# A four-layer graph network on one core: the diagonal of the adjacency as one strided operation, own terms between transposes, first gathers moved

## The chip, the cores and the metric

The kernel runs on one NeuronCore of one Trainium2 chip. The metric is the device time of one execution in microseconds (us); less is better. The core has five instruction streams that run side by side and meet only through semaphores: TensorE (PE, with its weight loads PEld), VectorE (DVE), ScalarE (ACT), GpSimd (POOL, which here issues the indirect DMAs) and SyncE (SP, which here issues the plain DMAs).

## The reference

Four graph layers on 4096 nodes with 128 features and one dense 0/1 adjacency with ones on its diagonal. Each layer has the form `x = x + layer(relu(layernorm(x)), adj)`. The change touches the last two:

```python
def _L2_gnn_ref(X, A, W, b):
    A_tilde = A + eye(n)                      # the diagonal becomes 2
    deg = clip(A_tilde.sum(axis=1), 1e-12, None)
    A_norm = deg[:, None] ** -0.5 * A_tilde * deg[None, :] ** -0.5
    return relu((A_norm @ X) @ W.T + b)

def _L3_gnn_ref(x, adj, kernels, att_kernels):   # H = 2 heads, F = 64
    conv = einsum('nd,hdf->hnf', x, kernels)
    a_self = einsum('hnf,hf->hn', conv, att_kernels[:, :F])
    a_neigh = einsum('hnf,hf->hn', conv, att_kernels[:, F:])
    scores = elu(a_self[:, :, None] + a_neigh[:, None, :])
    mask = exp(adj * -1e10) * -1e10              # 0 at an edge, -1e10 elsewhere
    p = softmax(scores + mask[None], axis=-1)
    return einsum('hnm,hmf->hnf', p, conv)       # heads side by side
```

## The kernel before

**Tiling.** The adjacency lives in SBUF as `adj8`, 128 partitions x 32 tiles x 4096 columns of one byte. Partition `p` of tile `t` is node `32p + t`, so the diagonal of tile `t` lies in the columns `32q + t`: 128 bytes, 32 bytes apart, in each tile. `T` is 32 tiles, `J` is 8 blocks of 512 nodes.

**What sets the order.** Every engine runs its own program in written order; nothing reorders work but the waits. `c.up` and `c.wait` are a running count that DVE keeps of its own results.

**End of the second layer.** DVE's last step there is `finish1`. POOL scatters 20 tiles of far rows to `attended_rows` (L685); SP waits for all of them (`far_put`) and then loads the whole of `x` back (L431, 2 MB). DVE waits for that load (`xr_in`, L1643) and starts the third layer with an addition (L1644).

**Third layer.** After layernorm and transposes, DVE adds the identity to the diagonal with 32 operations of 128x128, one for each tile (L1661). Only then it enters `dve_features`, which first raises `part3` (L551). ACT copies PE's features out of PSUM when `part3` allows (L542, L546), DVE splits each group of four tiles into three bf16 parts (L559 to L563), and after the eighth group PE aggregates with `adj8` (L572).

**Last layer.** DVE normalises block `j`, PE transposes it (L508), ACT stores it to `ht` (L518). PE then computes the heads' features and neighbour terms (L1113) and, after all of these, the own terms `s` (L1117, 32 products with two columns; the last raises `s_ps`). DVE subtracts the identity again (L1693, 32 operations), finds the range of the neighbour terms through a POOL reduction, writes 64 pieces of a one-byte indicator `ind` (L1719), and raises `ind` when all are written. PE counts with 1024 products `adj8 x ind` (L1128). From the counts DVE makes an upper bound for each row's score, rounds the own and neighbour terms into three bf16 parts (`cut`), PE turns them (L1133), ACT copies them (L900).

SP then stores these rows (`score_rows`, L443) and the own terms from `self_pair`, laid out as 128 partitions x 32 tiles x 2 heads (`self_terms`, L444), waits for the rows, and reads them back as `moving` and `fixed` (L448, L449, `rank_in`), on which PE's main loop waits (L1140). The main loop has 96 steps. From step 12 (`FIRST_STEP`) on, each step also carries one turn of far rows, which needs gathered table rows (POOL L708) and 20 gathered tiles of own terms (POOL L717, which waits for `self_out`). DVE clears `sum3` (L1759) after the rows are stored; POOL's first eight L708 gathers wait for that clearing.

## Time and profile before

| what | value |
|---|---|
| time, median of 3 runs | 2001.67 us (1999.88 to 2001.74) |
| the profiled execution: its own time | 2000.77 us |
| the profiled execution: its span in the trace | 1999.1 us |
| third layer, start of DVE's first operation to PE's first aggregate product | 1288.34 to 1352.34 us |
| last layer, PE's first transpose to its first product of the main loop | 1529.36 to 1659.79 us |
| main loop to the end | 1659.79 to 1999.1 us |

All trace times are microseconds from the span's start. A row of the timeline gives start, duration (of a merged run of operations, where xN follows), engine, line and operation, with the idle time before it and what ended it in brackets. PEclk is the granted TensorE clock: 0.50 is 1.2 GHz, 1.00 is 2.4 GHz. Lines are those of the kernel before unless said otherwise.

### The profile page before, as it was taken

How to read it: one execution, taken by the hardware profiler on the slowest of the kernel's cores; microseconds unless marked ns; L12 is line 12 of the kernel's file. 1: busy time of each engine (PE TensorE's matmuls, PEld its weight loads, DVE VectorE, ACT ScalarE, POOL GpSimd, SP SyncE). 2: the span in 40 equal slices, each digit the busy share in tenths (PEclk: the TensorE clock that was granted, in tenths of full speed). 3: DMA queues.
4: the chain of work that ended last, by engine and by line, in shares of the span. 5: the costliest groups of instructions: out<-in, count | busy, mean ns of one | idle time of the engine just before them, and what ended most of it. 6: DMA issues, size and time to landing. Idle time of an engine off the chain costs nothing.

```text
span 1999.1 us, 32178 instructions
## 1 busy us (share of the span) xinstructions
PE 1316.2 (66%) x8485; PEld 861.0 (43%) x8485; DVE 1460.5 (73%) x3624; ACT 681.2 (34%) x1335; POOL 845.9 (42%) x909
## 2 busy tenths in 40 slices
PE   4899972045556555553586766349998776777677
PEld 3566651034445444442464444245555771111111
DVE  5899992278888888876578788582226425999998
ACT  3666610000000000001467777230001105766776
POOL 0000004267767777730146665300001007777755
PEclk9899995555555555555799899659997797888899
DMA  4899921032221112232213222300000213222211
GB/s 129 288 318 331 322 48 46 8 86 50 49 47 48 50 50 50 50 35 81 65 33 69 47 58 40 108 1 1 1 1 0 93 4 18 40 44 53 45 46 41
DMA packets 127400, 144.54 MB, mean 72 GB/s; under 512 B 25106, under 2 KB 110387, under 8 KB 126905
## 3 DMA queue, kind: packets, MB, share of 16 engines
q1 hardware_dynamic: 101472, 93.08, 15.8%
q0 software_dynamic: 25824, 50.18, 12.0%
q8 instruction: 52, 0.85, 0.2%
q14 instruction: 52, 0.43, 0.1%
HBM read 125.52 MB, written 17.66 MB: 72 GB/s over the span
## 4 chain that ended last, share of the span: by engine, by line
PE 32%; DVE 23%; issue 19%; DMA 8%; POOL 8%; DVEq 8%; ACT 1%; SPq 1%; ACTq 0%; POOLq 0%
PE ps L977 9%; PE ps L572 9%; PE ps L1032 4%; POOL arena L653 3%; DVE arena L1764 3%; PE ps L1128 3%; DVEq L1427 3%; PE ps L992 3%; DVE arena L1810 3%; DMA arena<-unit_rows,arena 2%; DVE arena L1770 2%; DVE ps L1419 2%; POOL sorted_lists L610 2%; POOL small L717 1%; POOL attended_rows L685 1%
## 5 line engine op out<-in xcount | busy, mean ns | idle before, releaser
L1032 PE MATMUL ps<-ident_bf,arena 128*128 128x128 bf16 x2272 | 268.0, 312 | 251.1 <-DVE small L1419 217.0
L1032 PEld LDWEIGHTS ps<-ident_bf,arena 128*128 128x128 bf16 x2272 | 230.8, 146 | 288.5 <-DVE small L1419 253.9
L632 POOL DMA_INDIRECT arena<-v_table,index_now x320 | 306.5, 958 | 103.9 <-issue 64.9
L1153 PE MATMUL ps<-arena 128*65 128x512 f32 x384 | 210.4, 676 | 47.4 <-DVE arena L1770 47.2
L708 POOL DMA_INDIRECT arena<-head_rows,arena x144 | 178.0, 1236 | 131.0 <-DVE arena L1759 80.5
L977 PE MATMUL ps<-arena,adj 128*128 128x385 bf16 x1024 | 211.3, 329 | 9.8 <-DVEq L1210 9.8
L653 POOL DMA_INDIRECT arena<-unit_rows,arena x144 | 138.8, 964 | 127.0 <-DVE arena L1573 49.8
L1251 DVE MAX8 arena<-ps 128x8 f32<-128x512 f32 x256 | 176.5, 690 | 8.9 <-PE ps L992 6.1
L1419 DVE CUSTOM_DVE_ANT_0 ps<-arena,ps,small 128x2048 f32<-128x2048 f32 x71 | 167.2, 2354 | 17.1 <-issue 13.2
L572 PE MATMUL ps<-arena,adj 128*128 128x384 bf16 x1024 | 170.0, 328 | 6.8 <-DVEq L1673 6.8
L1419 DVE CUSTOM_DVE_ANT_0 ps<-arena,ps 128x2048 f32<-128x2048 f32 x71 | 163.0, 2296 | 14.9 <-PE ps L1032 8.4
L1074 PE MATMUL ps<-arena 128*128 128x129 f32 x768 | 116.4, 299 | 76.3 <-DVE arena L1525 76.3
L1074 PEld LDWEIGHTS ps<-arena 128*128 128x128 f32 x768 | 104.4, 206 | 138.3 <-DVE arena L1525 117.4
L768 ACT ACTIVATE adj<-arena 128x1024 f32 x120 | 126.8, 1057 | 74.8 <-DMA arena<-adj_t 74.8
L786 ACT ACTIVATE arena<-small x71 | 14.4, 203 | 352.7 <-DVE small L1419 352.7
L572 PEld LDWEIGHTS ps<-arena,adj 128*128 128x128 fp8e4 x1024 | 100.1, 98 | 76.6 <-issue 9.5
L591 POOL DMA_DIRECT2D v_table<-arena x32 | 17.5, 548 | 265.4 <-DVE arena L1228 265.4
L1764 DVE SCALAR_TENSOR_TENSOR arena<-arena,ps 128x1024 f32<-128x1024 f32 x96 | 116.1, 1211 | 15.4 <-ACT arena L906 15.4
L1430 DVE TENSOR_TENSOR arena<-arena 128x128 f32 x320 | 93.6, 293 | 41.1 <-DVE arena L1430 26.6
L1068 PE MATMUL ps<-arena 128*128 128x512 f32 x192 | 116.7, 695 | 2.8 <-DVE arena L1506 2.8
L1770 DVE SCALAR_TENSOR_TENSOR arena<-arena,adj 128x1024 f32<-128x1024 f32 x96 | 116.6, 1215 | 0.2
L910 ACT ACTIVATE arena<-arena,small 128x1024 f32<-128x1024 f32 x96 | 109.2, 1137 | 15.8 <-DVE arena L1764 15.8
(267 smaller groups left out, 2239.9 us busy)
## 6 DMA issues: line engine op xcount, KB each, us to landing
arena<-adj_t SPq DMA_DIRECT2D x128, 512.0 KB, 5.3
arena<-v_table,index_now POOLq DMA_INDIRECT x320, 2.6
x_rows<-arena SPq DMA_DIRECT2D x2, 2048.0 KB, 11.4
arena<-unit_rows,arena POOLq DMA_INDIRECT x144
arena<-head_rows,arena POOLq DMA_INDIRECT x144
head_rows<-arena SPq DMA_DIRECT2D x1, 2112.0 KB, 6.7
unit_rows<-arena SPq DMA_DIRECT2D x1, 2096.0 KB, 7.1
v_table<-arena POOLq DMA_DIRECT2D x32, 64.0 KB, 4.6
```

The source lines that it names most:

```text
L572: ins = nc.tensor.matmul(ps[:, u, 0:width], adj8[:, t, i * P:(i + 1) * P], src[:, t, 0:width], start=(t == 0), stop=(t == T - 1))
L632: pool.indirect_dma_start(gathered[:, s % SLOTS, :], None, table, bass.IndirectOffsetOnAxis(index_now[:, s:s + 1].bitcast(U32), 0)).then_i ...
L653: pool.indirect_dma_start(to, None, table, bass.IndirectOffsetOnAxis(index.bitcast(U32), 0)).then_inc(sem(landing), 16)
L708: pool.indirect_dma_start(landed[:, to, :], None, table3, bass.IndirectOffsetOnAxis(index.bitcast(U32), 0)).then_inc(sem(landing), 16)
L977: ins = nc.tensor.matmul(ps[:, i % 2, 0:3 * F + 1], adj8[:, t, i * P:(i + 1) * P], gs[:, t, 0:3 * F + 1], start=(t == 0), stop=(t == T - 1))
L1032: ins = nc.tensor.matmul(ps[:, 4 * half + t // 4, (t % 4) * P:(t % 4 + 1) * P], column[:, tt:tt + 1].to_broadcast([P, P]), ident_bf[:], st ...
L1074: ins = nc.tensor.matmul(sums1(b, s)[:, 0:F + 1], work[:, u, s * P:(s + 1) * P], hp[:, t, 0:F + 1], start=(first and s % 2 == 0), stop=(la ...
L1153: ins = nc.tensor.matmul(ps[0:FH + 1, 4 + b * 2 + h, :], cp[:, t, h, :], work3[w][:, h, :], start=(t == 0), stop=(t == T - 1))
L1251: nc.vector.max(slots[:, u, k * 8:(k + 1) * 8], ps[:, 4 + k % 4, :]).then_inc(sem("ranked"), 1)
L1419: nc.vector.tensor_tensor_reduce(shown, vt[:, half * HB:(half + 1) * HB], shown, 1.0, rowmax if half else 0.0, ALU.mult, ALU.max, row_top[ ...
L1764: nc.vector.scalar_tensor_tensor(w, w, 1.0, ps[:, u * 2:u * 2 + 2, :].rearrange("p h n -> p (h n)"), ALU.min, ALU.max).then_inc(sem("score ...
L1770: nc.vector.scalar_tensor_tensor(w, w, F32_MAX, adj.to_broadcast([P, HEADS, NB]), ALU.min, ALU.mult).then_inc(sem("prob3"), 1)
```

## The change

The changed kernel does these things.

- `diagonal()` describes tiles 0 to 30 as one operand of 128 x 31 x 128 bytes (step 4097 between tiles, 32 within one) and tile 31 as a second one. The identity is added and subtracted with these two operations in place of 32.
- The addition now stands at the end of the second layer, ahead of the wait for `xr_in`.
- In the last layer PE's transposes are written out, and the own terms of block `j - 2` follow the transposes of block `j`, ahead of the features (L1113).
- `ind` moves to other bytes of the arena, each tile raises the semaphore by one, and PE waits for tile `t` ahead of the product of tile `t` in the first count alone.
- The own terms go out through PE: two transposes of 128 x 32 into PSUM with the rows' products, an ACT copy to `self_rows` (32 partitions x 256 numbers), and a store whose pieces are 1 KB. `self_pair` and its copy go away. SP's store waits for this copy (`rowt` at 2).
- POOL's first eight gathers no longer wait for `sum3`.

```diff
-        ind = view(16384, 4096, FP8).rearrange("p (t k) -> p t k", k=P)
+        ind = view(60928, 4096, FP8).rearrange("p (t k) -> p t k", k=P)
-        self_pair = small[:, 128:192].rearrange("p (i h) -> p i h", h=HEADS)
+        self_rows = small[0:T, 128:384].rearrange("p (q h) -> p q h", h=HEADS)
+        def diagonal():
+            rows = adj8[:].rearrange("p t n -> p (t n)")[:, 0:(T - 1) * (N + 1)].rearrange("p (t c) -> p t c", c=N + 1)
+            most = rows[:, :, 0:N].rearrange("p t (q s) -> p t q s", s=T)[:, :, :, 0]
+            return ((most, ident[:].unsqueeze(1).to_broadcast([P, T - 1, P])),
+                    (spread(adj8[:, T - 1, :], T - 1), ident[:]))
...
             sp.dma_start(rows_dram.rearrange("r a h (i q) -> (a h i) r q", q=P), rowt).then_inc(sem("rows_out"), 16)
-            sp.dma_start(self_dram.rearrange("(i q) h -> q i h", q=P), self_pair).then_inc(sem("self_out"), 16)
+            sp.wait_ge(sem("rowt"), 2)
+            sp.dma_start(self_dram.rearrange("(i q) h -> i q h", q=P), self_rows).then_inc(sem("self_out"), 16)
...
-            pool.wait_ge(sem("sum3"), 1)
             for s in range(LAND // 2):
...
+            nc.scalar.activation(self_rows, ps[0:T, 6, 0:2 * P].rearrange("p (h q) -> p q h", h=HEADS), ACT.Copy
+                                 ).then_inc(sem("rowt"), 1)
...
-            pe_front(pe, 3, work)
+            pe.wait_ge(sem("att"), 1)
+            def self_terms(j):
+                pe.wait_ge(sem("ht"), j + 3 * (J + 2) + 3)
+                for i in range(j * (NB // P), (j + 1) * (NB // P)):
+                    ins = nc.tensor.matmul(ps[:, 4, 2 * i:2 * i + 2], ht[:, i * P:(i + 1) * P], s_col, start=True, stop=True)
+                return ins
+            pe.sem_inc(sem("yt"), 2)
+            for j in range(J):
+                pe.wait_ge(sem("y"), j + 3 * J + 1)
+                pe.wait_ge(sem("ht"), j + 3 * (J + 2) + 1)
+                for k in range(4):
+                    ins = nc.tensor.transpose(ps[:, j % 2, k * F:(k + 1) * F], work[:, j % 2, k * F:(k + 1) * F], ident[:])
+                ins.then_inc(sem("yt"), 1)
+                if j >= 2:
+                    self_terms(j - 2)
+            self_terms(J - 2)
+            self_terms(J - 1).then_inc(sem("s_ps"), 1)
...
-            for i in range(T):
-                ins = nc.tensor.matmul(ps[:, 4, 2 * i:2 * i + 2], ht[:, i * P:(i + 1) * P], s_col, start=True, stop=True)
-            ins.then_inc(sem("s_ps"), 1)
             pe.wait_ge(sem("cp"), 2 + T // 2)
-            pe.wait_ge(sem("ind"), 1)
...
                     for t in range(T):
+                        if i == 0:
+                            pe.wait_ge(sem("ind"), t + 1)
...
+            for h in range(HEADS):
+                ins = nc.tensor.transpose(ps[0:T, 6, h * P:(h + 1) * P], parts[:, h * T:(h + 1) * T], ident[:])
             ins.then_inc(sem("cols_ps"), 1)
...
+            for d, one in diagonal():
+                c.up(nc.vector.tensor_tensor(d, d, one, ALU.add, saturate=False))
             dve.wait_ge(sem("xr_in"), 64)
...
-            for t in range(T):
-                d = spread(adj8[:, t, :], t)
-                c.up(nc.vector.tensor_tensor(d, d, ident[:], ALU.add, saturate=False))
             dve_features(dve, c, 2, work, gs2)
...
             dve_front(dve, c, 3, xr, work)
-            for t in range(T):
-                d = spread(adj8[:, t, :], t)
-                c.up(nc.vector.tensor_tensor(d, d, ident[:], ALU.subtract, saturate=False))
+            for d, one in diagonal():
+                c.up(nc.vector.tensor_tensor(d, d, one, ALU.subtract, saturate=False))
...
-                    c.up(nc.vector.tensor_scalar(ind[:, t, :][:, h * GRID:(h + 1) * GRID], theta[:, h, :],
-                                                 tile(tneigh, t)[:, h:h + 1], None, ALU.is_le, saturate=False))
-            c.wait(dve)
-            nc.vector.memset(zero_col, 0.0).then_inc(sem("ind"), 1)
+                    ins = nc.vector.tensor_scalar(ind[:, t, :][:, h * GRID:(h + 1) * GRID], theta[:, h, :],
+                                                  tile(tneigh, t)[:, h:h + 1], None, ALU.is_le, saturate=False)
+                ins.then_inc(sem("ind"), 1)
...
-            c.up(nc.vector.tensor_copy(self_pair, part_self.rearrange("p h i -> p i h")))
```

On DVE, at the seam between the second and the third layer, before (the first rows are the end of `finish1`, L1636 is the loop over further blocks that is skipped here, L1644 opens the third layer):

```order
L1537 TENSOR_SCALAR late<-ps,small 128x128 x3
L1636 REGISTER_ALU
L1636 COMPARE_AND_BRANCH
L1635 UNCONDITIONAL_BRANCH
L1644 TENSOR_TENSOR arena<-arena 128x2560 [waits xr_in]
L479 BN_STATS small<-arena 128x6 [waits dve_chain]
```

and after, in the same place:

```order
L1564 TENSOR_SCALAR late<-ps,small 128x128 x3
L1663 REGISTER_ALU
L1663 COMPARE_AND_BRANCH
L1662 UNCONDITIONAL_BRANCH
L1671 TENSOR_TENSOR adj<-adj,ident 128x31x128
L1671 TENSOR_TENSOR adj<-adj,ident 128x128
L1673 TENSOR_TENSOR arena<-arena 128x2560 [waits xr_in]
L487 BN_STATS small<-arena 128x6 [waits dve_chain]
```

The two additions moved in ahead of the wait; the 32 additions that stood between DVE's reciprocals (L1655) and the features are gone from there.

On PE, in the last layer, at the transposes, before (a loop of two blocks, run four times, and then the features):

```order
L506 REGISTER_ALU [waits y]
L508 MATMUL ps<-ident,arena 128x128 [waits ht]
L508 MATMUL ps<-ident,arena 128x128 x3
L503 REGISTER_ALU
L503 COMPARE_AND_BRANCH
L1113 MATMUL ps<-late,arena 128x130 [waits cp,att,ht]
```

and after, from the transposes of the third block on (L1129 transposes, L1121 own terms):

```order
L1129 MATMUL ps<-ident,arena 128x128 [waits ht,y]
L1129 MATMUL ps<-ident,arena 128x128 x3
L1121 MATMUL ps<-small,arena 128x2 [waits ht]
L1121 MATMUL ps<-small,arena 128x2 x3
L1129 MATMUL ps<-ident,arena 128x128 [waits ht,y]
L1129 MATMUL ps<-ident,arena 128x128 x3
```

Four own-term products now stand between the transposes of one block and of the next.

On PE, at the end of the features and the start of the counts, before:

```order
L1113 MATMUL ps<-late,arena 128x130 [waits cp]
L1113 MATMUL ps<-late,arena 128x130
L1117 MATMUL ps<-small,arena 128x2 x32
L1128 MATMUL ps<-arena,adj 128x128 [waits ind,cp]
L1128 MATMUL ps<-arena,adj 128x128 x255
```

and after:

```order
L1140 MATMUL ps<-late,arena 128x130 [waits cp]
L1140 MATMUL ps<-late,arena 128x130
L1153 MATMUL ps<-arena,adj 128x128 [waits ind,cp]
L1153 MATMUL ps<-arena,adj 128x128 [waits ind] x31
L1153 MATMUL ps<-arena,adj 128x128 x224
```

The 32 own-term products left the stretch between features and counts, and each of the first 32 counting products has a wait of its own.

## Rows read from the trace of the kernel before

**Rows 1.** Chain of waits, last layer: start, length, what it went through.

```profile
1540.77 15.20 PE ps L1113 x64
1555.97 11.01 PE ps L1117 x64
1567.16 10.45 DVE arena L1719 x64
1577.87 59.50 PE ps L1128 x1024
1643.47 16.80 DMA self_terms<-small
```

**Rows 2.** Timeline of DVE, third layer: start, duration, line, operation, idle before.

```profile
1288.34 2.83 DVE L1644 TENSOR_TENSOR arena<-arena 128x2560 f32<-128x2560 f32 x1 [17.18 <-DMA arena<-attended_rows]
...
1316.39 17.39 DVE L1661 TENSOR_TENSOR adj<-adj,ident 128x128 fp8e4<-128x128 fp8e4 x31
1333.50 0.93 DVE L559 TENSOR_TENSOR arena<-arena 128x512 f32<-128x512 f32 x1
...
1350.15 0.69 DVE L563 TENSOR_TENSOR arena<-arena 128x512 f32 x1
```

**Rows 3.** Timeline of all engines, third layer: first products, first copy.

```profile
1316.35 3.71 PE L527 MATMUL ps<-late,arena 128*128 128x128 f32 x16 [1.92 <-ACTq L533]
...
1327.35 1.14 ACT L542 ACTIVATE arena<-ps,small 128x128 f32<-128x128 f32 x4 [11.93 <-DVEq L551]
```

**Rows 4.** Timeline of all engines, end of the second layer.

```profile
1266.72 0.68 DVE L1525 TENSOR_TENSOR arena<-arena,adj 128x512 f32<-128x512 f32 x1
1266.80 1.45 POOL L685 DMA_INDIRECT attended_rows<-arena,control  x1 [0.30 <-issue]
...
1271.10 0.97 POOL L685 DMA_INDIRECT attended_rows<-arena,control  x1 [0.30 <-issue]
...
1273.64 0.97 POOL L685 DMA_INDIRECT attended_rows<-arena,control  x1 [0.30 <-issue]
...
1277.18 1.02 SPq L431 DMA_DIRECT2D arena<-attended_rows  x1
```

**Rows 5.** Timeline of all engines, early main loop.

```profile
1666.30 1.22 DVE L1770 SCALAR_TENSOR_TENSOR arena<-arena,adj 128x1024 f32<-128x1024 f32 x1
1666.37 1.96 POOL L717 DMA_INDIRECT small<-self_terms,control  x1 [0.30 <-issue]
```

**Rows 6.** Busy time by stretch: PE, PEld, DVE, ACT, POOL (x), PEclk, DMA share, GB/s.

```profile
1529.00:1541.00 12.00, 9.12 (x33) 5.96 (x34) 10.94 (x34) 4.78 (x8) 2.21 (x2) 0.50 0.00 0
...
1562.00:1567.00 5.00, 4.96 (x24) 4.88 (x23) 0.00 (x0) 0.00 (x0) 0.00 (x0) 0.50 0.97 305
```

**Rows 7.** Timeline of DVE, last layer: subtraction, thresholds.

```profile
1538.64 18.11 DVE L1693 TENSOR_TENSOR adj<-adj,ident 128x128 fp8e4<-128x128 fp8e4 x32
...
1558.58 0.54 DVE L1712 TENSOR_SCALAR late<-grid,small 128x64 f32<-128x64 f32 x2
```

**Rows 8.** Timeline of SP: store of the rows, first read back.

```profile
1643.04 0.39 SPq L443 DMA_DIRECT2D score_rows<-arena  x1
1644.93 1.10 SPq L448 DMA_DIRECT2D arena<-score_rows  x1
```

**Rows 9.** Timeline of PE: first product of the main loop.

```profile
1659.79 1.03 PE L1140 MATMUL ps<-arena 6*128 6x512 bf16 x4 [17.31 <-DMA arena<-score_rows]
```

**Rows 10.** DMA issues of the whole span: count, size, median us to landing.

```profile
arena<-x_rows SPq DMA_DIRECT2D x3, 256.0 KB, 3.0
...
deg_rows<-small SPq DMA_DIRECT2D x1, 16.0 KB, 18.2
```

**Rows 11.** Timeline of POOL: first and last of 20 gathers of own terms.

```profile
1660.53 0.94 POOL L717 DMA_INDIRECT small<-self_terms,control  x1 [2.02 <-DMA self_terms<-small]
...
1695.64 0.94 POOL L717 DMA_INDIRECT small<-self_terms,control  x1 [0.30 <-issue]
```

**Rows 12.** Timeline of DVE: step 12 of the main loop.

```profile
1698.09 0.32 DVE L1792 TENSOR_TENSOR small<-arena,small 128x4 f32<-128x4 f32 x2 [6.07 <-DMA small<-self_terms,control]
```

More of the change, by code:

```diff
@@ L1103, in _ @@
                     pe_aggregate(pe, b * 2 + u, u, "2", gs2, 3 * F, b * 2 + u + 1)
-            pe_front(pe, 3, work)
+            pe.wait_ge(sem("att"), 1)
[15 more added lines that the diff above has]
+            self_terms(J - 1).then_inc(sem("s_ps"), 1)
             pe.wait_ge(sem("ht"), 4 * (J + 2))
-            pe.wait_ge(sem("att"), 1)
             for g2 in range(T // 4):
@@ L1132, in _ @@
             for r in range(3):
-                ins = nc.tensor.matmul(ps[:, 5, r * P:(r + 1) * P], cut[:, r, :], ident_bf[:], start=True, stop=True)
+                nc.tensor.matmul(ps[:, 5, r * P:(r + 1) * P], cut[:, r, :], ident_bf[:], start=True, stop=True)
+            for h in range(HEADS):
+                ins = nc.tensor.transpose(ps[0:T, 6, h * P:(h + 1) * P], parts[:, h * T:(h + 1) * T], ident[:])
             ins.then_inc(sem("cols_ps"), 1)
```

## The prediction

> **What bounds the kernel now.** I read the chain of waits first, for the stretches in which the edits lie, then the timelines of the waiting engine and of the one waited for. Three stretches matter, and each has another bound.
>
> At the start of the third layer DVE sits idle for 17.18 us until `x` has come back [rows 2]. That load leaves SP only at 1277.18, 3.54 us after the start of POOL's last scatter at 1273.64 [rows 4]: the chain there is POOL's scatters, then DMA. Later 31 of the 32 additions to the diagonal take 17.39 us, and the features start behind them at 1333.50 and end at 1350.84 [rows 2].
>
> In the last layer the chain runs through PE's features (15.20 us), the own terms (11.01), DVE's indicator (10.45) and PE's counts (59.50), one after the other [rows 1]. The 18.11 us of subtractions end at 1556.75, where the features end, so they cost nothing [rows 7].
>
> After the counts the rows are stored at 1643.04 and read back from 1644.93 [rows 8], but PE starts the main loop only at 1659.79, after 17.31 us of idleness [rows 9]. In that time the store of the own terms takes 16.80 us [rows 1]. At step 12 DVE idles another 6.07 us, for POOL's gathers of own terms [rows 12].
>
> **The third layer: additions removed and moved.** ACT already had the first features in PSUM and waited 11.93 us for a DVE queue that was full of additions [rows 3]. Without them ACT starts behind PE's first group. In the trace eight groups then take DVE 1350.84 - 1333.50 = 17.3 us [rows 2]; with the same rhythm from about 1320.4 (PE ends its first group, half of 16 records, at 1318.2 [rows 3], ACT's two steps take some 2 us behind it) they end at 1337.7. **Removed: 13.1 us**, all on the path.
>
> The two operations put back at the seam start when `finish1` ends, at 1271.15 (17.18 before 1288.34). How long is the one of 3968 bytes a partition? No row shows it. Above: 31 x 0.561 us = 17.4, if bytes 32 apart cost by the byte and merging saves nothing [rows 2]. Below: a contiguous operation of this kind does 512 columns in 0.68 us, 1.33 ns each [rows 4], so 5.3 us. The start-up that merging saves is small: DVE's 64 indicator pieces of 64 columns take 0.163 us each [rows 1], of which 0.085 would be columns at 1.33 ns, so 31 x 0.08 = 2.5 us, giving 14.9. I take 16.5, from the row with the same bytes and step. It ends at 1287.65, the small one 0.6 later: DVE itself would lose nothing against 1288.34.
>
> But POOL does. At 1266.72 DVE runs a TENSOR_TENSOR with both inputs in SBUF until 1267.40; POOL's scatter that starts at 1266.80 takes 1.45 us, ending 0.85 after DVE's operation, where an undisturbed one takes 0.97 [rows 4]. A gather of 1.96 us ends 0.81 after DVE's end in the same way [rows 5]. So a POOL operation that reads its indices waits for the end of such a DVE operation and then needs 0.85 us. The diagonal's operation has both inputs in SBUF (`adj8`, `ident`). At 1271.15 two or three of the 20 scatters are still to come: those after the one at 1271.10, which starts in the same 0.1 us as DVE [rows 4]. Held until 1287.65, the next ends at 1288.5, the last starts at 1288.8 (1290.1 if three were held), and the load of `x` leaves 3.54 later: at 1292.3 or 1293.6 instead of 1277.18. **Added: 15.2 to 16.4, I take 15.7.** In general it is the operation's length less 0.8. The third layer's edit so costs 15.7 - 13.1 = **+2.6 us**.
>
> The longest such wait in the rows is 1.0 us, under an operation of 1.2. The Trainium skill (SBUF — State Buffer, "SBUF: two separate sides") has the port pair as an exclusive lock held for the whole instruction, also by a DVE operation with two SBUF inputs against a GpSimd operation that reads SBUF; by that the merged operation holds POOL to its end, where 31 separate ones would let it in between. By waits no longer than the rows show, 2.5 us would be added and the edit would gain 10.6.
>
> On the length, the Trainium skill (Vector Engine (DVE) Microarchitecture Reference, "Measured stream behaviour on trn2") gives 2.50 ns a column for small non-adjacent steps. An estimate from that page is 9.9 us, an edit that gains 4 us and a time of 1982.5; for the single additions it would give some 0.4 us where the trace has 0.561, so I stay with the trace.
>
> **The last layer up to the counts.** The own terms (64 records in 11.01 us [rows 1]) move between the transposes. There are hardly pauses: PE is busy 9.12 of 12 us there [rows 6]. At the lower clock, 0.50, 24 records of own terms take 4.96 us, 0.2 each [rows 6], so four own terms (8 records) take 1.65 and four transposes 1.12 (a record takes 0.28 [rows 6]). From the third block on a block takes PE 2.75 us instead of 1.38. Features start at 1551.6 instead of 1540.77 and end 15.2 later at 1566.8, as late as the own terms ended before. Nothing of them is hidden; they only change place, and lose the part that ran at 1.00. The threshold chain (range, POOL reduction, thresholds) took from 1555.97 to 1559.12 beside the own terms [rows 1, 7]; now it follows the features, so DVE starts the indicator at 1570.0 instead of 1567.16: 2.8 later. The merged subtraction (17 us from 1542.8) ends at 1560, 7 us ahead: free. If the features came 7 us earlier it would be the bound.
>
> PE no longer waits for all of the indicator. The first tile of counts ends with it (1570.0 + 10.5 + 0.1 = 1580.6); 31 of 32 tiles remain, 57.6 us by proportion: 1638.2 against 1637.37. **+0.8 us**: the wait taken away is worth one tile.
>
> **After the counts.** From there to the rows' store took 5.7 us; now the copy to `self_pair` is gone (0.1) and two transposes are added (0.55): store at 1644.3, landed 1.9 later [rows 8] at 1646.2. The read back takes some 1.7 us to issue (the first issue took 1.10 [rows 8]). Then how long to land? In the trace 13 us, beside 4096 pieces of 8 bytes of the own terms; the store of degrees, also 4096 tiny pieces, took 18.2 us with nothing beside it [rows 10], so pieces, not bytes, set that time. The new store has 32 pieces of 1 KB. Without the crowd I take 2.5 us, between the 1.9 of the rows' 96 KB [rows 8] and the 3.0 of 256 KB [rows 10]: PE starts at 1650.4 instead of 1659.79. **-9.4 us**, with the +0.8 and the transposes in it. If the landing were 13 us by itself: +1.2.
>
> POOL's first eight gathers go ahead of this, beside the counts: off the path, worth nothing by themselves. The own terms are stored at 1644.8 and landed at 1646.8, so POOL gathers from 1647.1 instead of 1660.53 [rows 11]. Some six gathers at 1.25 us pass before DVE's first masking operation at 1654.6; the other 14 at the 1.9 that the last 17 of them needed on average until 1696.6 [rows 11] bring the last one in at 1682.6. DVE reaches step 12 at 1692.0 - 9.4 = 1682.6. **-5.8 us** of the 6.07, at most a wait of 0.3 stays. From step 12 on the loop is the same, shifted. ACT's copy and SP's new wait hold only the own terms' store and the read back behind it, and by less than the rows' landing.
>
> **The sum.** +2.6 - 9.4 - 5.8 = -12.6 us. From the profiled execution's 2000.77 (span 1999.1 and 1.7 around it) that is 1988.2; the median of the runs is 0.9 above that execution, so **1989**. With the operation between 14.9 and 17.4, two or three scatters held, and the landing between 1.9 and 4, this case spans 1985 to 1994.
>
> **The rivals.**
> 1. The merged operation is short (5 to 12 us), since the single ones' 0.56 us were mostly hand-over. At 5.3 the edit gains 8.5: **1978**. For it: the bytes are few; against it: the start-up in rows 1. Chance 0.14.
> 2. POOL is not held: it gets its indices before DVE starts, or in between. The edit gains 12.6, since DVE's operations end at 1288.3: **1974**. Against it: rows 4 and 5. Chance 0.13.
> 3. PE's clock rises to 1.00 in the denser mix of transposes and own terms. Then the blocks go at DVE's pace, the features end near 1556 and counts 11 us earlier: **1978**. Against it: 0.50 at 9.12 of 12 us busy, and 0.50 with own terms alone at 4.96 of 5 [rows 6]. Chance 0.09.
> 4. The read back is slow by itself (three partitions, 8 KB each): main loop 1.2 later, no wait at step 12, **1999**, no change. Chance 0.06.
> 5. Slower: the merged operation costs more per byte than the single ones, as its inner rows jump. At 35 us the scatters are held for 34.2 (edit +21.2) and the subtraction ends at 1578.4 instead of hiding before 1567.5 (+10.9); with -15.2 from the rest **2018**. It decides from 27 us on, 6.7 ns a byte where rows 2 have 4.4. Chance 0.06.
>
> **How the numbers follow.** My case has 0.52. Faster by over 0.2% (4 us, about what a measurement of this kernel tells from no change) is my case with rivals 1 to 3: 0.88; same 0.06; slower 0.06. The range runs from below rival 2, 1972, to 1996; rivals 4 and 5 lie outside.
>
> **What would show it.** Right: POOL's scatter near 1272.4 lasts some 15 us; SP's load of `x` leaves after 1290; the aggregate starts within 5 us of 1352; own terms fill PE at 0.50 and counts end within 2 us of 1637; the main loop starts some 9 us earlier against the counts' end; DVE's wait at step 12 is under 1 us. Wrong: an undisturbed scatter (rival 2), a merged operation under 12 us (1), PEclk at 1.00 before the features (3), a landing over 5 us (4), a merged operation over 20 us (5).

## The result: one kernel, two times

| | before | changed |
|---|---|---|
| first measurement, median (lowest to highest) | 2000.79 us (1999.88 to 2001.74, 4 runs) | 1975.52 us (1973.13 to 1976.51, 4 runs) |
| ratio | | 0.9867 (0.9853 to 0.9882) |
| second measurement | 2000.82 us (10 runs) | 1981.31 us (1972.06 to 1989.05, 6 runs) |
| ratio | | 0.9902 (0.9872 to 0.9931) |
| profiled execution of the first, span | 1999.1 us | 1974.8 us |

The change makes the kernel faster, by 25.3 us in the first measurement where 12.7 were forecast. The second measurement shows why: its six executions lie in two groups, 1972.06, 1974.39, 1976.46 and 1986.16, 1987.58, 1989.05 us. The forecast of 1989 us is the time of the upper group; the first measurement had fallen into the lower one four times out of four.

**Where the time went in the profiled execution.** The spans differ by 24.3 us. From the two timelines:

| stretch | before | changed | difference | forecast |
|---|---|---|---|---|
| start to the end of `finish1` | 1271.16 | 1274.40 | +3.2 | 0 |
| end of `finish1` to PE's first aggregate product | 81.18 | 71.97 | -9.2 | +2.6 |
| from there to the first transpose of the last layer | 177.02 | 176.26 | -0.8 | 0 |
| first transpose to the end of the counts | 108.00 | 108.58 | +0.6 | +0.8 |
| end of the counts to the main loop | 22.43 | 10.31 | -12.1 | -10.2 |
| main loop to DVE's first far turn (step 12) | 38.30 | 34.65 | -3.7 | -5.8 |
| from there to the end | 301.01 | 298.63 | -2.4 | 0 |

The first row is not the change's doing: with the same code up to there `finish1` ended anywhere from 1268.5 to 1276.0 in the profiles of this study. The last stretch took 298.5 to 300.7 in those of them whose far turns begin at step 12, so how much of its 2.4 us is the change's can't be told.

**The seam.** The chain of waits of the changed kernel (start, length, what it went through) now runs through DVE, where before it waited 17.18 us for the load [rows 2]:

```profile
1269.25 3.60 PE ps L1083 x32
1274.40 2.75 issue
1277.15 18.41 DVE adj L1671 x2
1295.56 2.66 DVE arena L1673
```

`issue` is time in which DVE waits for nothing that the profile shows. The timeline of all engines in the same place (start, duration, engine, line; the last scatters of POOL, the merged addition, the load of `x`):

```profile
1275.71 0.97 POOL L693 DMA_INDIRECT attended_rows<-arena,control  x1 [0.31 <-issue]
1276.98 0.97 POOL L693 DMA_INDIRECT attended_rows<-arena,control  x1 [0.30 <-issue]
1277.15 17.88 DVE L1671 TENSOR_TENSOR adj<-adj,ident 128x3968 fp8e4<-128x3968 fp8e4 x1 [2.75 <-issue]
...
1280.41 0.75 SPq L438 DMA_DIRECT2D arena<-attended_rows  x1
```

The addition starts 2.75 us behind `finish1`, and by then POOL has begun its last scatter, 0.17 us earlier. That scatter takes its undisturbed 0.97 us [rows 4], and the load leaves 6.01 us behind `finish1`, as it did before (6.02).

**The last layer up to the counts.** PE's timeline (the pairs of transposes and own terms, then features and counts) and DVE's (merged subtraction, range, indicator):

```profile
1534.18 1.71 PE L1121 MATMUL ps<-small,arena 128*128 128x2 f32 x8
1535.74 1.09 PE L1129 MATMUL ps<-ident,arena 128*128 128x128 f32 x4
...
1544.06 15.20 PE L1140 MATMUL ps<-late,arena 128*128 128x130 f32 x64
1563.02 68.19 PE L1153 MATMUL ps<-arena,adj 128*128 128x128 fp8e4 x1024 [3.75 <-DVE arena L1744]
```

```profile
1535.90 18.62 DVE L1718 TENSOR_TENSOR adj<-adj,ident 128x3968 fp8e4<-128x3968 fp8e4 x2
1560.03 0.17 DVE L1721 COPY arena<-arena 128x64 f32<-128x64 f32 x1 [5.51 <-issue]
...
1562.46 0.25 DVE L1744 TENSOR_SCALAR arena<-late,arena 128x64 fp8e4<-128x64 f32 x1
```

And the granted clock there (busy us of PE, PEld, DVE, ACT, POOL, then PEclk, DMA share, GB/s):

```profile
1526.00:1538.00 12.00, 12.00 (x60) 12.00 (x61) 8.10 (x21) 3.09 (x6) 1.96 (x2) 0.50 0.01 1
```

PE is busy all of the time at 0.50, 1.2 GHz; the own terms take 1.71 us a block on top of the transposes' 1.09. The features begin 21.4 us behind the first transpose (11.4 before: 1540.77 [rows 1] less 1529.36). The subtraction, hidden before [rows 7], is done at 1554.52, ahead of the features' end at 1559.26.

**After the counts.** SP's timeline (store of the rows, first read back), PE's first product of the main loop, and DVE's first far turn; they answer [rows 8], [rows 9] and [rows 12]:

```profile
1636.84 0.39 SPq L450 DMA_DIRECT2D score_rows<-arena  x1
...
1638.67 0.31 SPq L456 DMA_DIRECT2D arena<-score_rows  x1
```

```profile
1641.52 1.03 PE L1167 MATMUL ps<-arena 6*128 6x512 bf16 x4 [5.23 <-DMA arena<-score_rows]
```

```profile
1676.17 0.32 DVE L1815 TENSOR_TENSOR small<-arena,small 128x4 f32<-128x4 f32 x2 [3.69 <-DMA small<-self_terms,control]
```

From the rows' store to the main loop it is 4.68 us instead of 16.75; the wait for the own terms' gathers shrank from 6.07 to 3.69.

### The profile page after: what moved, and what is told of

Its sections match the earlier page's. It is cut to its first block, busy times and chain, and to the rows that moved or that the text cites. A ratio compares the mean times of both kernels' runs of the same rounds, so it can differ in the third digit from the quotient of the medians.

```text
span 1974.8 us, 32103 instructions
## 1 busy us (share of the span) xinstructions
PE 1326.3 (67%) x8487; PEld 869.1 (44%) x8487; DVE 1461.7 (74%) x3562; ACT 681.3 (35%) x1336; POOL 846.5 (43%) x909
## 4 chain that ended last, share of the span: by engine, by line
PE 33%; DVE 24%; issue 19%; DVEq 8%; DMA 7%; POOL 6%; ACT 1%; SPq 1%; ACTq 0%; POOLq 0%
PE ps L986 9%; PE ps L580 9%; PE ps L1041 4%; PE ps L1153 3%; DVE arena L1787 3%; DVEq L1454 3%; PE ps L1001 3%; DMA arena<-unit_rows,arena 3%; DVE arena L1833 3%; POOL arena L661 3%; DVE arena L1793 2%; DVE ps L1446 2%; PE ps L1083 2%; POOL sorted_lists L618 2%; POOL small L724 1%
## 5 line engine op out<-in xcount | busy, mean ns | idle before, releaser
L1278 DVE MAX8 arena<-ps 128x8 f32<-128x512 f32 x256 | 176.6, 690 | 10.3 <-PE ps L1001 7.5
## 6 DMA issues: line engine op xcount, KB each, us to landing
x_rows<-arena SPq DMA_DIRECT2D x2, 2048.0 KB, 11.5
```

The lines of the kernel that those rows point to most:

```text
L1278: nc.vector.max(slots[:, u, k * 8:(k + 1) * 8], ps[:, 4 + k % 4, :]).then_inc(sem("ranked"), 1)
```

## Experiments

Times are medians. Several kernels have the two groups of the changed kernel; there the groups are given apart. Before measured 1999.3 to 2002.0 us beside them, so a difference between kernels of two measurements can carry 2 to 3 us that is not theirs. The reference for a difference is the lower group of the changed kernel, 1974.6 us (median of seven), or its upper group, 1987.6 us (of three).

### The seam: does the addition hold the scatters, and why did it not?

**The addition early.**

```diff
             finish1(BLOCKS - 1, (BLOCKS - 1) % 2)
+            for d, one in diagonal():
+                c.up(nc.vector.tensor_tensor(d, d, one, ALU.add, saturate=False))
             blocks = dve.value_load(control[0:1, 1, 5:6], min_val=BLOCKS, max_val=J)
             with dve.If(blocks > BLOCKS):
...
-            for d, one in diagonal():
-                c.up(nc.vector.tensor_tensor(d, d, one, ALU.add, saturate=False))
             dve.wait_ge(sem("xr_in"), 64)
```

> Edit: the two additions of the merged diagonal stand right behind the last cosine of the known blocks, ahead of the read of the number of blocks and of the skipped loop (the output would be wrong for inputs with further blocks; these have none). In the changed kernel the merged operation began 2.75 us after that last cosine (1274.40 to 1277.15), when POOL had begun its last scatter 0.17 us before. Theory (a long operation of VectorE keeps POOL's scatters from starting; only the late start saved them): the operation starts within 0.1 us of the last cosine, the last two or three scatters stand until it ends (about 17.9 us), the load of x issues some 16.5 us later, the third layer's aggregate begins about 13 us later, and the whole is about 1988.5 us. Rival (POOL is never held by it): the scatters run beside the operation, the load of x stays, the operation ends 2.75 us earlier, and the whole is about 1972.5 us.

Measured: 1987.41 us (1984.69 to 1989.54), all four in one group. Timeline of all engines:

```profile
1269.52 1.13 DVE L1567 SCALAR_TENSOR_TENSOR late<-ps,small,late 128x128 f32<-128x128 f32 x4
1270.56 18.41 DVE L1662 TENSOR_TENSOR adj<-adj,ident 128x3968 fp8e4<-128x3968 fp8e4 x2
1270.70 18.67 POOL L693 DMA_INDIRECT attended_rows<-arena,control  x1 [0.30 <-issue]
1289.68 0.97 POOL L693 DMA_INDIRECT attended_rows<-arena,control  x1 [0.30 <-issue]
1290.95 0.96 POOL L693 DMA_INDIRECT attended_rows<-arena,control  x1 [0.30 <-issue]
1294.31 0.75 SPq L438 DMA_DIRECT2D arena<-attended_rows  x1
```

The scatter that starts 0.14 us behind the addition lasts 18.67 us in place of 0.97, two more stand behind it, and the load leaves 23.7 us behind `finish1`. The aggregate begins 84.74 us behind `finish1`; the forecast's sum (81.18 + 2.6) was 83.8. So the mechanism was right, and its price to 1 us.

**The same place, 32 single additions.**

```diff
-            for d, one in diagonal():
-                c.up(nc.vector.tensor_tensor(d, d, one, ALU.add, saturate=False))
+            for t in range(T):
+                d = spread(adj8[:, t, :], t)
+                c.up(nc.vector.tensor_tensor(d, d, ident[:], ALU.add, saturate=False))
```

> Edit: as the previous one, but with 32 additions of one tile each in that early place instead of two merged ones. Theory: POOL gets in between two of them, so that each of its last scatters waits at most one of them (about 0.56 us), the load of x moves by less than 1.5 us, VectorE is done some 18 us after the last cosine instead of 21.2, and the whole is about 1973.5 us. Rival (any work of VectorE in that place holds POOL until all of it is done): the load of x is some 16 us late, as with the merged one, and the whole is about 1988 us.

Measured: 1970.72 us (1969.87 to 1973.63). Timeline of all engines (L427 is SP's load of the far rows of `x`):

```profile
1272.38 17.37 DVE L1663 TENSOR_TENSOR adj<-adj,ident 128x128 fp8e4<-128x128 fp8e4 x32
1272.41 1.14 POOL L693 DMA_INDIRECT attended_rows<-arena,control  x1 [0.30 <-issue]
1273.85 1.20 POOL L693 DMA_INDIRECT attended_rows<-arena,control  x1 [0.31 <-issue]
1275.27 0.80 SPq L427 DMA_DIRECT2D arena<-x_rows  x1
1275.35 0.97 POOL L693 DMA_INDIRECT attended_rows<-arena,control  x1 [0.30 <-issue]
1280.88 0.75 SPq L438 DMA_DIRECT2D arena<-attended_rows  x1
```

The same bytes in the same place, and no scatter takes over 1.20 us. The 32 single operations take 17.37 us, the two merged ones 18.41: merging saved no time on DVE, and it made one piece that POOL can't get into.

The load of `x` is late all the same: it leaves 8.42 us behind `finish1`, 2.4 later than in the changed kernel, where less than 1.5 was expected. A view of SP's waits (the waiting line, what it waited for, us in total, times, longest) has:

```profile
SPq L430 <- DMA attended_rows<-arena,control: 3.7, 1, 3.7
```

The scatters' instructions got in, but the last one's data landed late. In the four profiles in which the last scatter starts behind SP's load of far rows (here 1275.35 against 1275.27) SP waits 3.7 to 6.1 us for that landing; in the nine in which it starts ahead of that load and isn't held, 1.0 to 1.5. No run moves that load alone, so that it is the cause is not shown.

**No skipped loop.**

```diff
-            blocks = dve.value_load(control[0:1, 1, 5:6], min_val=BLOCKS, max_val=J)
-            with dve.If(blocks > BLOCKS):
-                with dve.Fori(BLOCKS, blocks) as j:
...
-                    finish1(j, 1, True)
             for d, one in diagonal():
```

> Edit: VectorE's read of the number of blocks and its loop over further blocks, which these inputs skip, are left out in the third layer; the merged operation stays where it is in the text. Theory (the 2.75 us in which VectorE stood still are the jump over the skipped loop): the merged operation begins at once behind the last cosine, meets the last two or three scatters, and the run is like that with the early merged addition, about 1988 us. Rival (the gap comes from something else, the operation itself or its start-up): the gap stays near 2.7 us and the whole is about 1975.5 us.

Measured: 1988.28 us (1987.28 to 1990.24), one group. Timeline of all engines:

```profile
1273.96 1.12 DVE L1567 SCALAR_TENSOR_TENSOR late<-ps,small,late 128x128 f32<-128x128 f32 x4
1275.00 18.40 DVE L1662 TENSOR_TENSOR adj<-adj,ident 128x3968 fp8e4<-128x3968 fp8e4 x2
1275.13 18.67 POOL L693 DMA_INDIRECT attended_rows<-arena,control  x1 [0.30 <-issue]
1294.11 0.96 POOL L693 DMA_INDIRECT attended_rows<-arena,control  x1 [0.30 <-issue]
```

The gap is gone with the skipped loop, and the scatters are held: a faster DVE makes the kernel 13.7 us slower. The edit takes out the read of the number of blocks, the comparison and the loop together. In the changed kernel's chain of waits the comparison begins ahead of the end of `finish1` (1274.40) and takes 0.06 us:

```profile
1273.98 0.06 DVEq L1662
```

So the read and the comparison are over by then, and what is left for the gap is the jump over the loop. The Trainium skill (Runtime: NRT & Kernel Launch, "Instruction fetch mechanics") says that a taken branch to a place that hasn't been fetched yet must wait for that fetch; the gaps of 2.45 to 2.75 us agree. The DMA view of the gap counts three transfers on queues of kind `instruction`, but not for which engine, so no run here shows the fetch itself.

**The additions back in their old place.**

```diff
-            for d, one in diagonal():
-                c.up(nc.vector.tensor_tensor(d, d, one, ALU.add, saturate=False))
...
+            for t in range(T):
+                d = spread(adj8[:, t, :], t)
+                c.up(nc.vector.tensor_tensor(d, d, ident[:], ALU.add, saturate=False))
             dve_features(dve, c, 2, work, gs2)
```

> Edit: the 32 single additions go back to their old place behind the features' masks, all else as in the changed kernel. Theory (the third layer's edit alone is worth what the stretch from the last cosine to the aggregate lost, 81.18 less 71.97 = 9.2 us): about 1984.7 us. Rival (that stretch lost its time to other things, such as the load of x): less than 4 us slower than the changed kernel, under 1979.5 us.

Measured: 1985.70 us (1983.28 to 1989.26), 11.1 above the lower group, and 80.84 us from `finish1` to the aggregate, nearly the 81.18 of before. Against the upper group the third layer's edit is worth nothing (1985.7 and 1987.6).

### The two groups

The profile of a kernel that is told of below (the one with the gathers late, the same code at the seam) caught the other order. Timeline of all engines:

```profile
1273.12 18.41 DVE L1672 TENSOR_TENSOR adj<-adj,ident 128x3968 fp8e4<-128x3968 fp8e4 x2 [2.48 <-issue]
1273.26 18.67 POOL L693 DMA_INDIRECT attended_rows<-arena,control  x1 [0.30 <-issue]
...
1294.31 0.75 SPq L438 DMA_DIRECT2D arena<-attended_rows  x1
```

Here the jump took 2.48 us, the addition came 0.14 us ahead of the last scatter, and held it to its end; from `finish1` to the aggregate it took 84.76 us. So the changed kernel ran once more, and a version without the race.

> The changed kernel itself, once more. Theory (its addition and POOL's last scatter race with a margin of some 0.2 us, and other runs with that code lost it in 14 of 42 executions): with six to ten executions, some two or three of them lie 12 to 13 us above the others, at 1987 to 1989 us, and the others at 1973 to 1977 us. Rival (in the changed kernel the order is fixed, and the groups come from the other edits): all executions lie within 1973 to 1978 us.

Measured: three executions at 1972.06 to 1976.46 and three at 1986.16 to 1989.05 us. The profiled one is of the lower group; timeline of POOL and DVE:

```profile
1275.70 0.97 POOL L693 DMA_INDIRECT attended_rows<-arena,control  x1 [0.30 <-issue]
1276.82 18.42 DVE L1671 TENSOR_TENSOR adj<-adj,ident 128x3968 fp8e4<-128x3968 fp8e4 x2 [2.46 <-issue]
```

POOL's rhythm of 1.27 us stands here one scatter earlier against `finish1` (1.33 us behind it, where the first profile has 2.58), so that the margin is 1.12 us. The order thus hangs on two things that vary from one execution to the next: the phase of POOL's scatters and the length of the jump.

```diff
+            dve.wait_ge(sem("far_put"), 16 * FAR)
             for d, one in diagonal():
                 c.up(nc.vector.tensor_tensor(d, d, one, ALU.add, saturate=False))
```

> Edit: VectorE waits ahead of the merged addition until all scatters have landed, as SP does ahead of the load of x. Theory (the two groups are the held and the free last scatter): the addition starts at SP's issue of that load, 3.3 us later than in the profile of the changed kernel, no scatter is ever held, and all executions lie in one group at 1977 to 1980 us. Rival (the two groups have another cause): two groups remain, 12 to 13 us apart.

Measured: 1977.21 us, four executions from 1976.55 to 1977.80. The timeline shows the addition behind the scatters' landing:

```profile
1274.91 0.97 POOL L693 DMA_INDIRECT attended_rows<-arena,control  x1 [0.30 <-issue]
1278.58 18.41 DVE L1672 TENSOR_TENSOR adj<-adj,ident 128x3968 fp8e4<-128x3968 fp8e4 x2 [4.99 <-DMA attended_rows<-arena,control]
```

A wait of 2.2 us more on DVE costs 2.6 against the lower group, and none of the four executions lies in the upper one. Counted over all kernels with the changed kernel's code at the seam, 17 of 52 executions lie in an upper group; in the 26 executions of the six kernels whose long operation was split, moved back or placed behind the scatters, none does. The upper executions themselves have no trace but the one above; that they are held scatters is inferred from that trace, from the six profiled executions of lower groups, which all show the scatters free, from the distance (11 to 13 us between the groups' medians; the two kernels that always hold lie 12.8 and 13.7 above the lower group), and from their disappearance here.

### After the counts: what the store and the early gathers are worth

**The store of own terms as before.**

```diff
-            sp.wait_ge(sem("rowt"), 2)
-            sp.dma_start(self_dram.rearrange("(i q) h -> i q h", q=P), self_rows).then_inc(sem("self_out"), 16)
+            sp.dma_start(self_dram.rearrange("(i q) h -> q i h", q=P), self_pair).then_inc(sem("self_out"), 16)
```

> Edit: the own terms are stored as in the kernel before (4096 pieces of 8 bytes, without the two transposes to rows), all else as in the changed kernel. Theory (the main loop's start gained 12.07 us from the store of rows, and some 2 us more behind it in the wait of step 12): about 14 us slower than the changed kernel, 1989.5 us. Rival (the gain at the main loop's start belongs to the order of the work before it, not to the store): within 3 us of the changed kernel.

**POOL's first eight gathers behind the clearing again.**

```diff
+            pool.wait_ge(sem("sum3"), 1)
             for s in range(LAND // 2):
```

> Edit: POOL waits again for the clearing of the sums before the main loop's first eight gathers, as in the kernel before; all else as in the changed kernel. Theory (the early gathers are worth what POOL's queue ahead of the own-term gathers would cost): the clearing ends at 1641.6 in the changed kernel's times, the eight gathers take 10 us from there, the twenty own-term gathers begin at about 1652.4 instead of 1639.16, and the wait ahead of step 12 grows from 3.69 by some 13 us: 1988.5 us. Rival (the twenty gathers, or the table that they read, set step 12 and the eight lie beside other work): at most 2 us slower, 1977.5 us.

**Both of these.**

> Edit: both of the last two undone together: the own terms stored in 4096 pieces of 8 bytes, and POOL's first eight gathers behind the clearing; the rest as in the changed kernel. Undone one at a time they cost 15.0 us (store) and 12.8 us (gathers). Theory (both only set when the twenty own-term gathers can run; the slower of the two hides the other): the eight gathers lie beside the slow store, and the whole is as with the store alone undone, 1990.5 us (1988 to 1993). Rival (the two costs are separate and add up): 1975.5 + 15.0 + 12.8 = 2003.3 us.

From the timelines of SP, PE and DVE:

| kernel | rows' store to main loop | wait at step 12 | sum | time, lower group (upper) |
|---|---|---|---|---|
| before | 16.75 | 6.07 | 22.82 | |
| both undone | 15.22 | 7.32 | 22.54 | 1990.4 (2002.7) |
| store undone | 15.39 | 5.95 | 21.34 | 1989.4 (2002.4) |
| gathers undone | 5.34 | 16.05 | 21.39 | 1986.1 (1997.9) |
| changed | 4.68 | 3.69 | 8.37 | 1974.6 (1987.6) |

With the own terms stored in small pieces, SP's first read back and PE's first product of the main loop (timelines):

```profile
1639.85 1.10 SPq L455 DMA_DIRECT2D arena<-score_rows  x1
```

```profile
1653.36 1.03 PE L1162 MATMUL ps<-arena 6*128 6x512 bf16 x4 [15.94 <-DMA arena<-score_rows]
```

With the gathers behind the clearing, PE's and DVE's timeline:

```profile
1650.62 1.03 PE L1168 MATMUL ps<-arena 6*128 6x512 bf16 x4 [5.90 <-DMA arena<-score_rows]
```

```profile
1698.00 0.32 DVE L1816 TENSOR_TENSOR small<-arena,small 128x4 f32<-128x4 f32 x2 [16.05 <-DMA small<-self_terms,control]
```

The costs don't add up: undone one at a time they cost 14.8 and 11.5 us, undone together 15.8, not 26. Each edit alone brings 1.2 us in the sum of the two stretches, no more than that sum varies among the eleven profiles that have both edits and far turns from step 12 (7.2 to 8.6); the pair brings 14.2. In the times, each kernel taken against the kernel before as measured beside it, the store alone gains 2.1 us, the early gathers alone 1.6 and the pair 15.2. With the store alone the main loop starts early, and then stands at step 12, since POOL first issues eight gathers that wait for the clearing. With the early gathers alone the own terms still land late.

### The own terms, and better versions

**The own terms behind the features**, with DVE's indicator waiting for them (as before), and without that wait:

```diff
-                if j >= 2:
-                    self_terms(j - 2)
-            self_terms(J - 2)
-            self_terms(J - 1).then_inc(sem("s_ps"), 1)
...
+            for j in range(J):
+                ins = self_terms(j)
+            ins.then_inc(sem("s_ps"), 1)
             pe.wait_ge(sem("cp"), 2 + T // 2)
...
-            dve.wait_ge(sem("s_ps"), 1)
```

(the last line only in the second kernel)

> Edit: the 32 own-term groups of TensorE stand behind the features again, and VectorE's indicator waits for them, as in the kernel before; all else as in the changed kernel. Theory (the pauses give back what the slower groups among the weight loads cost; the move is worth little): from 2 us faster to 0.5 us slower than the changed kernel, 1973.5 to 1976 us. Rival (the pauses hide most of the own terms' 17 us): 8 us or more slower, 1983.5 us.

> Edit: the own-term groups stand behind the features, and VectorE's indicator no longer waits for them, so that they run on TensorE while VectorE makes the first tiles of the indicator. Theory (the indicator's start is set by the features' end, and the own terms lie beside VectorE's work): the features end some 9 us earlier and the main loop's start follows, about 1967.5 us. Rival (the counts wait for TensorE, which now has the own terms ahead of them, and the end of the counts stays): 1974 to 1977 us.

Measured: with the wait 1976.2 us in the lower group (1972.90 to 1977.80; two executions at 1986 and 1988), 1.6 above the changed kernel, which these runs can't tell from nothing: the move between the transposes hides next to nothing. Without the wait 1966.2 us (1966.06 to 1969.82; two at 1979), 8.3 faster. Timelines of DVE and PE of the second:

```profile
1552.10 10.33 DVE L1742 TENSOR_SCALAR arena<-late,arena 128x64 fp8e4<-128x64 f32 x63
```

```profile
1532.98 15.20 PE L1136 MATMUL ps<-late,arena 128*128 128x130 f32 x64 [0.80 <-ACT arena L526]
1548.01 11.96 PE L1121 MATMUL ps<-small,arena 128*128 128x2 f32 x64
1559.83 59.08 PE L1152 MATMUL ps<-arena,adj 128*128 128x128 fp8e4 x1024
```

The cover for the own terms is DVE's indicator, not the pauses between the transposes: they now lie beside its 10.3 us, and the counts follow without a wait on it.

**The diagonal by column blocks** of 128 nodes, in the pauses of the aggregate:

```diff
-            for d, one in diagonal():
-                c.up(nc.vector.tensor_tensor(d, d, one, ALU.add, saturate=False))
+            diagonal_block(0, ALU.add)
+            diagonal_block(1, ALU.add)
...
+                    if more:
+                        diagonal_block(i + 2, ALU.add)
                     dve.wait_ge(sem("agg2"), i + 1)
...
+                    diagonal_block(i, ALU.subtract)
```

The loop over the aggregate's blocks is written out for it, with one more wait of DVE for its own results in each block.

> Edit: the diagonal is added by column block of 128 nodes: two blocks at the old place, each further one ahead of the wait for a block's sum, and taken off again behind each block, instead of one addition of all and one subtraction of all. Theory: the merged operation's 18.4 us ahead of the features' masks shrink to about 2, the masks stand 3 to 4 us earlier, and the aggregate begins about 3.5 us earlier: 1972 us. Rival (the smaller operations make each block's masks late and the aggregate is longer): the gain is used up, 1975 to 1978 us.

Measured: 1972.72 us (1970.79 to 1977.56), one group, 1.9 below the lower group of the changed kernel. In its profile, of the slowest of the four, the aggregate starts 71.84 us behind `finish1`, no earlier than the 71.97 of the changed kernel. Timeline of all engines:

```profile
1276.87 0.80 SPq L427 DMA_DIRECT2D arena<-x_rows  x1
1278.02 0.97 POOL L693 DMA_INDIRECT attended_rows<-arena,control  x1 [0.30 <-issue]
1284.85 0.75 SPq L438 DMA_DIRECT2D arena<-attended_rows  x1
1294.92 2.83 DVE L1682 TENSOR_TENSOR arena<-arena 128x2560 f32<-128x2560 f32 x1 [17.14 <-DMA arena<-attended_rows]
```

DVE is free early, but waits 17.14 us for the load, which left 10.7 us behind `finish1`: the last scatter starts behind the load of far rows here too, and SP waits 6.1 us for its landing. The expected gain of 3.5 us isn't there in that execution; no scatter is held.

**The two gains together** (single additions early, own terms beside the indicator), and with the first far turn at step 14:

```diff
-FIRST_STEP = 12
+FIRST_STEP = 14
```

> Edit: the two that gained, together: 32 single additions right behind the last cosine of the known blocks (taken off and put back inside the skipped loop, so that inputs with further blocks stay right), and the own terms behind the features with an indicator that doesn't wait for them. Theory (they lie in different stretches and add up: 4.8 and 7.4 us): 1963.3 us. Rival (the end is set elsewhere, in the main loop, and takes back part of it): 1966 to 1968 us.

> Edit: as the previous one, and the main loop's first far turn moves from step 12 to step 14. Theory (the wait of 3.69 us ahead of step 12 is for the twenty own-term gathers, and two steps of about 2.4 us cover it): 3 us faster than the previous one, 1960.3 us. Rival (the far turns, packed into two steps fewer, make the later steps longer): as fast as the previous one or slower, 1963 to 1966 us.

Measured: 1961.53 us (1959.64 to 1964.77), ratio to before 0.981 (0.9796 to 0.9823), the best median of the study; it lies 13.1 below the lower group, so the two gains, 3.9 and 8.3, add up as far as these runs tell. With `FIRST_STEP = 14`: 1962.27 us (1959.26 to 1963.84), no gain. The wait at step 12 (2.38 us) is gone there, but from the main loop's start to the end it is 334.63 us where it was 334.61: what the wait gave is lost again in the steps behind it.

## Why the prediction was right and wrong

**The seam.** The step that failed is "at 1271.15 two or three of the 20 scatters are still to come": it let the addition start at `finish1`'s end. Between the two stands the skipped loop, and the jump over it takes DVE 2.45 to 2.75 us, for which the prediction has no term. In that time the last scatters get in, or all but one. The forecast so named the right mechanism and price for an order that the kernel takes in a part of its executions: +2.6 us for the stretch were forecast, and the kernels and the execution in which scatters were held took 84.74, 82.44 and 84.76 us, +1.3 to +3.6. In the others rival 2 came true, by the first of its two ways: POOL gets its indices before DVE starts, because DVE comes late. Its time, 1974, fits better than its price: it took a gain of 12.6 us for the stretch, and 9.2 were measured.

At the seam of the kernel before, the jump was covered by the 17.18 us of waiting [rows 2], and what is covered leaves no row. The skipped loop stood in the program, though, and its price was put at nothing without a reason.

The terms of that stretch, one by one. The merged operation takes 17.88 us where 16.5 were taken (bounds 14.9 to 17.4, so it lies outside), 4.51 ns a byte against the single ones' 0.561 us for 128, 4.4. Rivals 1 and 5 are out. The Trainium skill's 2.50 ns a column, measured on 4-byte words (Vector Engine (DVE) Microarchitecture Reference, "Measured stream behaviour on trn2"), from which the prediction worked out an estimate of 9.9 us, differs from the 17.88 measured, and the measurement decides. Held scatters delay the load by 17.65 us in the early version and in the held execution (23.66 less 6.01) and by 16.4 in the version without the loop; with the operation 1.4 longer than taken, the forecast's 15.2 to 16.4 would be 16.6 to 17.8. The rows show 18.67 us for a scatter that began 0.14 us behind the operation and 0.97 for one that began 0.17 us ahead of it. The Trainium skill has a lock that whoever comes first keeps for its whole instruction (SBUF — State Buffer, "SBUF: two separate sides"); the trace agrees. The 13.1 us of removed additions were right; in the free order 3.1 of them go to DVE, which reaches the load's landing 20.25 us behind `finish1` where it was there at 17.18, and 0.7 to its first operation, 3.56 us in place of 2.83.

**The last layer up to the counts.** Right: clock at 0.50 (rival 3 out), features 10.0 us later against the first transpose (forecast 10.8), indicator 2.0 later (2.8), counts 0.6 later (0.8). The subtraction stayed hidden.

**After the counts.** The sum was right, its split was not: from the first transpose to step 12 the forecast was -9.4 - 5.8 = -15.2, and the traces have 168.73 and 153.54 us, -15.2. That the two errors cancel to a tenth is luck. The main loop's start gained 2.1 more (118.9 us from the first transpose, 130.4 before): the read back's four issues passed in 0.95 us where 1.7 were taken, the data landed 1.9 us behind the last, where 2.5 were, and the rows' store came 0.7 earlier. The wait at step 12 stayed at 3.69 us (2.47 in the second profile) where at most 0.3 was forecast. Counted from the first gather of own terms (1639.16), DVE came to step 12 after 33.3 us where the forecast has 35.5, and the last own terms were in after 37.0 where it has 35.5. Rival 4 (a read back slow by itself) is out, with the landing 1.9 us behind the last issue. What the prediction had wrong here shows in no number of it: it called the early gathers worth nothing by themselves. By themselves they gain little (1.2 us in the two stretches, 1.6 in the time); but without them the store gains hardly more.

**The chances.** The range, 1972 to 1996, holds both groups. My case and rival 2 were taken for two kernels of which one exists; they are two orders of the same one.

## What to carry to other kernels

Where a long DVE operation with two SBUF inputs is put beside a chain of POOL's indirect DMAs, look at which of the two starts first, and if that hangs on a fraction of a microsecond, split the operation or put it behind the chain: 2.6 us of waiting bought off a 13 us loss in a third of the executions. Merging many strided operations into one saves nothing where the bytes set the time, and makes a piece that nobody gets into. Two edits that feed the same later wait have to be undone both ways, one at a time and together, before either is given a price.

## What the runs showed of the hardware

- A jump over a skipped loop keeps DVE still for 2.45 to 2.75 us at the seam, and nothing shows but an `issue` gap; without the loop the next operation starts within 0.1 us. SP's jump over its own skipped loop shows no such gap: its comparison starts at 1280.1 in the changed kernel, and its next load leaves at 1280.41.
- The in-place addition on one-byte elements 32 apart takes 4.4 to 4.5 ns an element, merged or not, 17.4 us for 32 operations and 18.4 for two.
- A POOL scatter that comes 0.14 us too late stands for all of DVE's operation, 18.67 us, though no semaphore stands between the two; operations of 0.56 us in its place let its instruction through with at most 0.23 us lost. Its data is another matter: where the last scatter started behind a plain load of SP, SP waited 3.7 to 6.1 us for its landing, not 1.0 to 1.5.
- Four read-back issues took 0.25 to 0.31 us each when the store ahead of them was in 32 pieces of 1 KB, and the first of them 1.10 us when it was in 4096 of 8 bytes; the rows' way out and back shrank from 16.75 to 4.68 us.
